# Two attention layers with two expert mixtures: stores of the sparse mixture issued by ScalarE, its last routing part one step earlier, three pieces of work placed elsewhere in the first attention

### What is the reference?

```python
x = x + _L0_xattn_ref(_layernorm(x, axis=-1), ctx_1024, ctx_1024, L0_xattn_Wq, ..., L0_xattn_Er)
x = x + _L0_ffn_ref(_layernorm(x, axis=-1), L0_ffn_Wr, L0_ffn_W1, L0_ffn_W2, L0_ffn_W3)
x = x + _L1_xattn_ref(...)
x = x + _L1_ffn_ref(...)

# _L0_xattn_ref: 16 heads of 8
attn = (QK + Srel) / math.sqrt(dh)
attn = jax.nn.softmax(jnp.where(causal[None, None], attn, -jnp.inf), axis=-1)
out = jnp.einsum('bhst,bhtd->bhsd', attn, v)

# _L0_ffn_ref: DIM = 128, NUM_EXPERTS = 8, TOP_K = 2, HIDDEN = 192
gate_logits = xf @ Wr
w, idx = jax.lax.top_k(gate_logits, TOP_K)
w = jax.nn.softmax(w, axis=-1)
comb = jnp.sum(w[:, :, None] * jax.nn.one_hot(idx, NUM_EXPERTS, dtype=w.dtype), axis=1)
h = jnp.einsum('nc,ech->neh', xf, W1)
g = jnp.einsum('nc,ech->neh', xf, W3)
y = jnp.einsum('neh,ehc->nec', jax.nn.silu(h) * g, W2)
out = jnp.einsum('nec,ne->nc', y, comb)
```

### Which lines change?

- Mixture: each store of output slots is issued by ScalarE right behind its copy into `ys`, and no longer by SyncE.
- Mixture, last quarter: choice, places, shares and owners on VectorE, logits and ranks on ScalarE and TensorE, and the turned input move one step earlier; the normalization moves from behind step 1 to behind the tanhs of step 0; the statistics move into the first attention's block, ahead of the barrier.
- First attention: the owners of the first half move from batch 6 to the end of batch 7; two of sixteen scatters move from one slot of GpSimd to the next; for the tenth fill of the ring, TensorE lends the bank behind two score matmuls and the transposes rather than ahead of them.

```diff
--- before.py
+++ after.py
@@ -397,7 +397,7 @@
             statistics(1, 1)
             normalize(1, 1)
             SHARED = {(2, 3): 1, (4, 0): 1, (4, 2): 1, (4, 3): 1, (5, 3): 1, (6, 0): 1, (6, 1): 1,
-                      (6, 2): 1, (6, 3): 1, (7, 3): 1}
+                      (6, 3): 1, (7, 3): 2}
             FINAL = {(2, 3): 2, (4, 3): 4, (6, 3): 6}
 
             def routing(b, g):
@@ -437,6 +437,8 @@
                     less_max(b, 3)
                 routing(b, 3)
             output(B - 1, 1)
+            dve.wait_ge(x_new, B)
+            next(ahead["vector"])
             next(ahead["vector"])
 
         @block.scalar
@@ -724,16 +726,18 @@
                 if begun:
                     weighted(b - 1, 1 - p, 3)
                 if (b + 1, 10) in LENT:
+                    scores(b, p, 2, two)
                     lend(b + 1, 10)
-                    scores(b, p, 2, two)
+                    transposed(b, 1, two)
                     relative(*n, 1, third)
+                    relative(*n, 2, two)
                 else:
                     if more:
                         relative(*n, 1, third)
                     scores(b, p, 2, two)
-                if more:
-                    relative(*n, 2, two)
-                transposed(b, 1, two)
+                    if more:
+                        relative(*n, 2, two)
+                    transposed(b, 1, two)
                 scores(b, p, 2, third)
                 if more:
                     relative(*n, 2, third)
@@ -954,31 +958,18 @@
             after(sp, turned_full, s - LOADS + 1)
             sp.dma_start(xt[:, s % LOADS, 0:n, :], rows_of(slots, TILES * h + j, n)).then_inc(x_in[s % LOADS], 16)
 
-        def store(s):
-            h, j, n = STEPS[s]
-            sp.wait_ge(ys_ready, s + 1)
-            sp.dma_start(rows_of(slots_out, TILES * h + j, n), ys[:, s % 2, 0:n, :]).then_inc(y_out[s % 2], 16)
-
         for s in range(LOADS):
             load(s)
         yield
         sp.dma_start(Wd[:].rearrange("k (e f) -> k e f", f=ROW)[:, :, 0:2 * D], d["m0_Wd"]).then_inc(wd_in, 16)
         for s in range(N):
             if s == SECOND:
-                store(s - 2)
-                load(s)
-                load(s + 1)
-                store(s - 1)
-                load(s + 2)
-                load(s + 3)
-            elif 2 <= s != SECOND + 1:
-                store(s - 2)
+                for i in range(s, s + LOADS):
+                    load(i)
             if s + LOADS < N and not SECOND - LOADS <= s < SECOND:
                 load(s + LOADS)
             if s in ahead_at["sync"]:
                 next(ahead["sync"])
-        for s in range(N - 2, N):
-            store(s)
 
     SECOND = N // PARTS
 
@@ -1024,10 +1015,10 @@
         yield
         scatter(0, range(1, 2))
         yield
-        scatter(0, range(2, 4))
+        scatter(0, range(2, 3))
         yield
         inverse_deviation(2)
-        scatter(0, range(4, PART))
+        scatter(0, range(3, PART))
         yield
         inverse_deviation(3)
         next(ahead["gpsimd"])
@@ -1142,21 +1133,23 @@
             if k == 1:
                 places(0)
                 yield
+            if k == 2:
+                owners(0)
+                yield
+            if k == 2:
+                statistics(3)
+                yield
             shares(k)
             yield
-            if k == 1:
-                owners(0)
-                yield
-        statistics(3)
         for s in range(N):
+            if s == 2:
+                choose(3)
             if s == 3:
-                choose(3)
-            if s == 4:
                 places(1)
             hidden(s)
+            if s == 4:
+                shares(3)
             if s == 5:
-                shares(3)
-            if s == 6:
                 owners(1)
             if s in COMBINE:
                 combine(dve, COMBINE.index(s))
@@ -1215,6 +1208,9 @@
             act.wait_ge(y_full, s + 1)
             after(act, y_out[s % 2], 16 * (s // 2))
             nc.scalar.copy(ys[:, s % 2, 0:n, :], y[:, 0:n * P].rearrange("p (n d) -> p n d", d=D)).then_inc(ys_ready, 1)
+            h, j, _ = STEPS[s]
+            act.wait_ge(ys_ready, s + 1)
+            act.dma_start(rows_of(slots_out, TILES * h + j, n), ys[:, s % 2, 0:n, :]).then_inc(y_out[s % 2], 16)
 
         for k in range(3):
             normalize(k)
@@ -1238,14 +1234,16 @@
                 out(s - 1)
                 input_turned(s)
                 input_turned(s + 1)
+            if s == 2:
+                logits(3)
             if s == 3:
-                logits(3)
-            if s == 4:
                 ranks(1)
             tanhs(s)
-            if s == 2:
+            if s == 0:
+                normalize(3)
+            if s == 1:
                 turned_input(3)
-            if s == 4:
+            if s == 3:
                 gate(3)
             if s + 2 < N and not SECOND - 2 <= s < SECOND:
                 input_turned(s + 2)
@@ -1253,8 +1251,6 @@
                 hidden_turned(s - 1)
             if s >= 2 and not SECOND <= s < SECOND + 2:
                 out(s - 2)
-            if s == 1:
-                normalize(3)
             if s in ahead_at["scalar"]:
                 next(ahead["scalar"])
         hidden_turned(N - 1)
```

### What does the profiler show before the change?

The page is one execution under the profiler, slowest core; times in us unless marked ns, Lnnn a source line. Parts: engine busy times, 40 slices in busy tenths (PEclk is TensorE's granted clock), DMA queues, the critical chain, the costliest instruction groups (busy, mean ns, idle before and its releaser), DMA issues. The chain is left out here.

```text
span 621.5 us, 11815 instructions
## 1 busy us (share of the span) xinstructions
PE 542.0 (87%) x3456; PEld 376.2 (61%) x3456; DVE 422.5 (68%) x1474; ACT 386.5 (62%) x828; POOL 261.8 (42%) x249
## 2 busy tenths in 40 slices
PE   3778898888888877996997999999999887999997
PEld 2455566566565654774785666667666555676764
DVE  3285766668666766661764788888888674878863
ACT  2567777767765544662674687778678754455443
POOL 5245554645643781374533503130121402554543
PEclk9699999999997879997998999999999998999999
DMA  8799999898895992455332302210410101000000
GB/s 268 225 337 313 295 308 310 246 318 263 269 265 159 313 341 63 103 149 150 91 85 72 78 9 52 44 43 18 129 34 1 35 1 40 1 18 0 19 18 17
DMA packets 106990, 85.46 MB, mean 138 GB/s; under 512 B 7440, under 2 KB 102672, under 8 KB 106800
## 3 DMA queue, kind: packets, MB, share of 16 engines
q1 hardware_dynamic: 103728, 79.91, 43.9%
q0 software_dynamic: 2192, 4.72, 2.5%
q10 hardware_dynamic: 1008, 0.08, 0.1%
HBM read 39.86 MB, written 36.44 MB: 123 GB/s over the span
## 5 line engine op out<-in xcount | busy, mean ns | idle before, releaser
L273 POOL TENSOR_TENSOR a_Tm<-a_T,a_rowmax 128x512 f32<-128x512 f32 (+1 forms) x58 | 85.0, 1469 | 92.0 <-DVE a_rowmax L348 89.2
L1618 DVE TENSOR_REDUCE a_nmax<-bank 128x2 f32<-128x512 f32 x128 | 87.2, 695 | 21.2 <-PE bank L1843 14.0
L1740 ACT ACTIVATE a_PT<-bank 128x512 f32<-128x512 f32 x128 | 74.0, 608 | 37.1 <-PE bank L1860 36.9
L348 DVE CUSTOM_DVE_ANT_0 a_T<-bank,a_tr 128x128 f32<-128x128 f32 (+1 forms) x256 | 75.4, 353 | 20.6 <-PE bank L645 20.5
L495 ACT COPY a_qe<-bank 128x512 f32<-128x512 f32 x96 | 54.8, 596 | 32.1 <-PE bank L634 28.4
L2524 PE MATMUL bank<-m_s_xparts,m_s_parts 128*128 128x512 f32 x216 | 67.6, 449 | 1.0 <-PEq L2009 0.9
L503 ACT ACTIVATE a_PT<-bank 128x512 f32<-128x512 f32 x96 | 54.6, 608 | 17.4 <-PE bank L654 16.5
L1860 PE MATMUL bank<-a_qm,a_kmask 128*128 128x256 f32 x256 | 62.7, 327 | 1.7 <-DVE a_qm L1627 0.8
L2206 POOL TENSOR_TENSOR m_s_hid<-m_s_scaled,m_s_bcS 128x512 f32<-128x512 f32 x32 | 41.2, 1291 | 49.9 <-DVE m_s_scaled L2344 43.1
L654 PE MATMUL bank<-identity,a_Tm 128*128 128x128 f32 x384 | 55.3, 281 | 7.9 <-ACT a_PT L503 4.3
L1860 PEld LDWEIGHTS bank<-a_qm,a_kmask 128*128 128x128 f32 x256 | 42.3, 191 | 27.0 <-issue 17.6
(11 more groups left out here) (215 smaller groups left out, 1148.1 us busy)
## 6 DMA issues: line engine op xcount, KB each, us to landing
relative_scores<-a_qe SPq DMA_DIRECT2D x32, 512.0 KB, 4.9
a_tr<-relative_scores SPq DMA_DIRECT2D x32, 512.0 KB, 6.2
relative_scores<-a_qe SPq DMA_DIRECT2D x32, 256.0 KB, 4.5
a_tr<-relative_scores SPq DMA_DIRECT2D x32, 256.0 KB, 4.7
a_kmask<-a_kst SPq DMA_DIRECT2D x64, 128.0 KB, 4.2
m_s_xt<-m_slots SPq DMA_DIRECT2D x22, 128.0 KB, 2.6
m_slots_out<-m_s_ys SPq DMA_DIRECT2D x22, 128.0 KB, 1.8
m_slots<-m_s_zeros SPq DMA_DIRECT2D x6, 384.0 KB, 7.4
```

Of the source, the lines that this page charges most:

```text
L273: nc.gpsimd.tensor_tensor(Tm[:, g % 2, :, c], T[:, g % 2, :, c], rowmax[:, g % 2, t, :].unsqueeze(2).to_broadcast([P, HH, P * (t + 1)]), A ...
L348: ins = nc.vector.tensor_tensor_reduce(out=T[:, g % 2, hh, c], in0=src[:, k * n:k * n + n], in1=tr[:, g, hh, c], scale=1.0, scalar=LOWEST, ...
L1618: nc.vector.tensor_reduce(nmax[:, g % 2, f // 2, c:c + QUAD + 1:QUAD], score_bank(u, f)[:].rearrange("p (h j) -> p h j", j=S), AX.X, ALU.m ...
L1740: nc.scalar.activation(PT[:, g % 2, f].rearrange("p j i -> p (j i)"), stb[f % 2][:], ACT.Exp, scale=SCALE).then_inc(pt_ready, 1)
```

### How fast was the old version?

| | us |
|---|---|
| median of 3 runs (lowest, highest) | 624.37 (622.45, 626.82) |
| the profiled execution: time, span | 623.31, 621.5 |
| TensorE, VectorE, ScalarE, GpSimd busy | 542.0, 422.5, 386.5, 261.8 |
| first attention, up to about | 246.0 |
| mixture's first half, second half, from about | 246.1, 289.8 |
| second attention's own block, from about | 335.6 |
| matmuls of step 3 and of step 4 begin | 255.24, 259.08 |
| last scatter of the second half | 281.98 to 282.94 |
| SyncE: twelve transfers for the second attention, issued | 275.39 to 280.9 |
| SyncE: first load of the second half, issued | 287.07 |
| issue of one store by SyncE | 0.36 |

### What was predicted before the run?

TensorE, busy for nearly all of a mixture step, was taken to set the pace there. Gains of 2.6 (earlier second half), 2.4 (clock) and 1 us (attention) sum to 6 us, giving 618.4 us, range 613.5 to 623.5.

### Did it help?

The edit saved 1.2% of the run time.

| | before | after |
|---|---|---|
| median of 4 runs (lowest, highest), us | 623.41 (621.85, 626.82) | 616.47 (615.65, 617.81) |
| ratio, 95% interval | | 0.9876 (0.9841 to 0.9911) |
| profiled execution: time, span | 623.31, 621.5 | 615.65, 613.8 |

The changed kernel is 6.9 us shorter by the medians, 5.5 to 9.9 us by the interval. The spans of the two profiled executions differ by 7.7 us. To see where, the two traces are cut at the same instructions. The output copies of ScalarE in the first attention (`a_OT`, two for each batch) are marks that every kernel of this study has. The second attention's own block is taken to begin with GpSimd's first memset of it (335.59 and 329.89).

A forecast was written before the change was run, and what follows sets the result against it.

The forecast's parts named there:

- The stores: Mixture, turn of the halves: with stores on ScalarE's own queue, its copy's 2.81 us wait for a store goes.
- ScalarE's load: Mixture steps: a store may cost ScalarE 0.4 us a step, mostly absorbed by idle times of 0.28 and 0.31 us.
- way to the other side: Mixture steps carrying next attention's activations: 24 stores each delay the chain 0.45 us, 10.8 us lost, about 629 us; held unlikely.
- Scatters and load: Mixture's second half: scatters end near 280, not 282.94, loads no longer last; first turn near 287.2, not 289.85: 2.6 us.
- The barrier: Before the mixture: last statistics now ahead of the barrier, which VectorE reaches last, cost about 1 us.
- The clock: TensorE behind the pause between mixture halves: shorter pause, clock doesn't fall, about 2.4 us back from slow groups up to 297.
- The attention: First attention: scatter pair leaves GpSimd's way before the last batch, owners fill VectorE's 3.54 us wait; 1 us for both.

### Why the total was right and some of its terms were wrong

The forecast was 618.4 us, 6.0 less than the 624.4 known then; measured were 616.47 against 623.41, 6.9 less. The gain has two causes. The first is the order of SyncE's queue, and it is shown from both sides: with the stores alone moved to ScalarE the kernel took 619.19 us against 624.41, and with everything but the stores changed it took 619.97 against 622.94, 3.0 less instead of 6.9, so that about 4 us go with them. The second is in the first attention, and it is shown from one side only: with the moves of owners, scatters and lending alone the kernel took 619.52 against 624.41, but with everything except these moves it took 618.64 against 624.41, 5.8 less, and its interval overlaps that of the whole change. So their time in that stretch is clear, as told below, and how much of it the whole kernel keeps beside the stores is not.

**The stores: right.** The forecast said that ScalarE's 2.81 us wait for a store would go. It went. Before, SyncE issued eleven transfers of the next attention (the forecast says twelve) from 275.39 to 280.9 ahead of a waiting store, and the second half's load went out at 287.07; after, those transfers are issued from 262.82 on, since SyncE waits for no output copy any more, and the load goes out at 280.12. In the kernel with only the stores back on SyncE the wait is 2.50 us again and the load goes out at 285.15. The traces of all eight kernels part here: from the ninth copy of output slots in the mixture's first half to the tenth the four with the stores on SyncE take 4.16 to 4.63 us, the four with them on ScalarE 1.97 or 1.98. The stores themselves are no faster: from issue to landing the median of a full store is 1.8 us in both kernels. The Trainium skill, DMA: Bandwidth & Descriptors, section "Issuing engines are not separate DMA queues", says that starting transfers on several engines saves only the time of the issuing sequencer, since all run on the same 16 engines, and the equal landing times agree. It calls that time usually small beside the transfer; here it was 5.5 us of issuing in front of one store.

**ScalarE's load: right.** The forecast took most of a store's issue as absorbed, and named as the danger that each delays the chain by 0.45 us. A store takes 0.37 us, the first tanh of a step comes 0.22 us later within it, and the output copies follow each other every 2.84 us in both kernels (303.39 and 306.23 before, 266.62 and 269.46 after). The forecast's way to the other side, 10.8 us lost in the steps that carry the next attention's work too, did not come: there the copies follow each other every 3.70 us before (312.89 and 316.59) and every 3.71 after (306.63 and 310.34). In both kinds of step the pace is that of the kernel before.

**Scatters and load: right, with another successor.** The forecast had the second half's first turn 2.6 us earlier, with the cost at the barrier counted in. From the last output copy of the first attention to that turn it is 47.23 us instead of 49.12, so 1.9 us earlier; 0.6 us of what is missing is a cost of the attention's moves (below). The scatters were expected to end near 280 and did at 278.53. What TensorE then waits for is no load: the turn starts 2.03 us after its last matmul with "issue" as the releaser, and in its program only the read of the second half's owners into registers stands there; that this read is the wait is inferred from the program, as no run left it out. With the stores moved and the routing not, it waits 3.15 us for the load instead. With the routing moved and the stores not, the scatters end at 277.27 and the load still goes out at 285.15 behind the stores, so the routing step can pay only once the stores are moved. It is worth about 1.5 us there (40.04 us from the barrier to the turn against 41.49 and 41.61 in the two kernels with stores moved and routing not; the kernel with the mixture's part alone has 43.21, with a granted clock of 0.57 from 250 to 258). The statistics ahead of the barrier take most of that away, so that the sum is 0.4 us in the traces (47.23 against 47.61), and the times can't tell it from nothing.

**The barrier: right for the statistics, with one cost left out.** About 1 us was counted for them. From the last output copy to the end of the barrier the four traces whose granted clock stayed at 1.00 there have 5.39 us (neither moved), 6.00 (owners moved), 6.54 (statistics moved) and 7.19 (both): 1.2 for the statistics, as forecast, and 0.6 for the owners, which the forecast had at nothing. With the owners at the end of batch 7, TensorE's next matmul comes 2.10 to 2.17 us behind that copy, after 2.17 to 2.24 us of "issue" in which its program reads the owners; with the owners in batch 6 it comes after 1.48 or 1.49. In the four traces whose clock fell there (0.66 in the five microseconds before the barrier) the stretch is 6.83 us with neither moved, 7.56 and 7.45 with the owners and 7.43 with both, so that the statistics then cost nothing.

**The clock: wrong.** The forecast counted 2.4 us because a shorter pause would spare TensorE the fall of its clock. It fell all the same. The first four up products behind the pause take 2.77 us in both kernels, and the granted clock is 0.50, the 1.2 GHz level, in both. Here are the stretches ahead of the fall and over it, before and then after (us, busy us of PE, PEld, DVE, ACT and POOL with instructions, granted clock, DMA share, GB/s):

```profile
280.00:285.00 5.00, 2.18 (x16) 1.60 (x14) 0.71 (x2) 1.81 (x5) 4.33 (x5) 1.00 0.68 199
285.00:290.00 5.00, 2.47 (x13) 2.04 (x14) 0.00 (x0) 0.70 (x3) 0.02 (x1) 0.64 0.38 111
```

```profile
280.00:285.00 5.00, 2.04 (x15) 1.63 (x14) 0.00 (x0) 1.01 (x4) 0.55 (x2) 0.88 0.61 170
285.00:290.00 5.00, 4.45 (x11) 2.63 (x12) 0.98 (x3) 1.62 (x5) 1.95 (x2) 0.50 0.25 71
```

From 280 to 285 TensorE was busy for 2.18 us in one kernel and for 2.04 in the other. The single waits had become shorter (2.85 us before, 2.03 after), but between them lie only short pieces of work. What came back is the end of the slow stretch: the first group of four up products at the full level starts 7.66 us behind the turn before (297.51) and 7.12 us behind it after.

```profile
292.01 1.46 PE L1314 MATMUL bank<-m_s_W,m_s_xT 128*128 x4
```

So this term is about 0.5 us, not 2.4.

**The attention: mis-sized.** One microsecond was counted for the owners and the scatters; the lending was not priced. The traces of the four kernels that have the three moves give 32.73, 32.74, 32.85 and 32.90 us from the twelfth to the last output copy, those of the three that have none of them 38.07, 37.30 and 37.16: about 4.7 us. The forecast priced the place where the owners go, a wait of VectorE before the output, and not the place that they leave. There they stood for 2.2 us between two batches of scores, and TensorE waited for VectorE, 2.04, 2.06 and 1.52 us in the three traces; in the five with the owners moved this wait is gone from that place. With the owners alone moved, the stretch was 35.76 us, since TensorE now waited 2.48 us for GpSimd behind four scatters. Only with the scatters split and the bank lent later as well are 4.7 us kept, and which of these two does it is not shown.

One term was some 1.9 us too large, one 3.7 us too small and one 0.7 us too large, and single traces stand several microseconds apart where nothing was changed (below). That the total was met is in good part luck and says little on the terms.

**What stays open.** Stores alone (5.2 us) and attention alone (4.9) add up to more than the whole change (6.9), and the two together, without the routing, took 617.66 against 622.94, 5.3 us less. Each interval is about 3.5 to 4.5 us wide, so the parts may add or may overlap; the times do not decide. Of the stores' 4 to 5 us some 2.5 are seen at the turn of the halves, and the rest has no line of its own. Part of the scatter is no work of the change: at the twelfth output copy the eight traces stand anywhere from 201.46 to 206.36 us. They part by 3.1 us already at the third copy (81.74 to 84.86), before anything that the change moves has run. And from the beginning of the second attention's own block the same code takes from 283.9 to 287.2 us.

### What carries over to other kernels?

When work is moved, price the place that it leaves as well as the place that it goes to, and look at what comes next on every engine: here part of one move's gain was lost to the next wait until a second engine was cleared too. Where one queue issues transfers for several stages in program order, look for a short store behind a long row of loads; here another engine with 0.4 us to spare for each store was enough. A clock term should be counted only if the pause really goes: here making the longest wait 0.8 us shorter did not keep the clock up. And a cost of a microsecond should be read from traces at the same granted clock: the pair of the kernel before and the one with the owners alone moved would price the owners at the barrier at 2.1 us (5.39 and 7.45), where pairs at full clock give 0.6.

### What did the runs show of the hardware?

TensorE's granted clock varies between executions of the same instructions, and here that cost 1.4 us at one place. The last four up products before the first barrier took 1.53 us in the kernel before and 2.76 us in the kernel with the stores alone moved (granted clock 1.00 and 0.66 in the five microseconds before the barrier's end), and the barrier then ended 6.83 us after the last output copy instead of 5.39, although nothing ahead of the barrier differs between the two programs.

```profile
244.30 1.53 PE L1318 MATMUL bank<-m_s_W,m_s_xT 128*128 x4
```

```profile
243.71 2.76 PE L1308 MATMUL bank<-m_s_W,m_s_xT 128*128 x4
```
